# Edge runs renumbered, keys of later groups made within the build, a ring of eight edge loads

### What is the reference?

```python
agg = segment_sum(h[src], dst, N)          # needed 9 times, with different h
deg = segment_sum(ones, dst, N)
# the L1 layers add the edge features first:
agg = segment_sum((h[src] + edge_attr) @ W1.T, dst, N)
# the last stage: 5 steps of a gated unit, each with its own agg
x = layernorm(x + stage(x))                # four times
```

### What does the change do?

- Window w was row w // 5, group w % 5 of the key tables; it is now row w % 125, group w // 125. One gather therefore holds 125 consecutive windows, and each group has row numbers of its own (a sixth set is for the edge features).
- Before the loop only the keys of the first 125 windows and those of the edge features are made. Those of groups 1 to 4 are made in the loop, after blocks 2, 5, 8 and 11. Each block waits for the keys that it needs.
- The two blocks of the program (keys, build) become one, without the join between them. The flag that chooses a general path is computed in the loop and read at its end.
- Blocks have 16 windows instead of 20; there are five PSUM banks for the units instead of six.
- The ring of edge feature loads has 8 runs instead of 6, and their addresses are read four registers at a time.
- In the layers, loads of the weights move from SyncE's queue to ScalarE's, and the store of the inverse degrees goes after three copies instead of eight.

```diff
-BLK = 20
+BLK = 16
-ERING = 6
-LAST_QUAD_AT = 133
+ERING = 8
+LAST_QUAD_AT = 135
+KEYS_AFTER = {2: 1, 5: 2, 8: 3, 11: 4}
...
-        unit_banks = PS[0:4] + PS[6:8]
+        unit_banks = PS[0:4] + PS[6:7]
+        key_bank = PS[7]
...
             def _(sp):
-                load_flag("sp", sp)
+                sp.wait_ge(erows_ready, 1)
                 for j in range(NE):
-                    first = sp.value_load(rows_i[0:1, j:j + 1], min_val=0, max_val=E)
+                    if j % QUAD == 0:
+                        n = min(QUAD, NE - j)
+                        _, firsts = nc.values_load_multi_w_load_instructions(
+                            rows_i[0:1, j:j + n], engines=(mybir.EngineType.SP,), min_val=0, max_val=E)
+                    first = firsts[j % QUAD]
                     if j >= ERING:
                         sp.wait_ge(quad_done, (j - ERING) // QUAD + 1)
...
             def _(dve):
...
+                def keys_of(g):
+                    pairs = got[:, 2 * SLOTS * g:2 * SLOTS * (g + 1)].rearrange("p (e k) -> p e k", k=2)
+                    dve.wait_ge(win_in[g], 16)
+                    if g:
+                        dve.wait_ge(keys_turned, g)
+                    dve.tensor_scalar(tile, pairs[:, :, 0], 1.0 / 128, 0.5 / 128 - 0.5, ALU.mult, ALU.add)
+                    step(dve.tensor_scalar(q, pairs[:, :, 1], bounds[:, g:g + 1], 8.0, ALU.subtract, ALU.min))
+                    step(dve.tensor_scalar(tile, tile, MAGIC, MAGIC, ALU.add, ALU.subtract))
+                    dve.scalar_tensor_tensor(out=mkey_f, in0=tile, scalar=float(W), in1=q,
+                                             op0=ALU.mult, op1=ALU.add).then_inc(keys_ready, 1)
+                    dve.tensor_scalar(q2, q, float(W - 1), 200.0, ALU.subtract, ALU.mult)
+                    step(dve.scalar_tensor_tensor(out=inner, in0=tile, scalar=-128.0, in1=pairs[:, :, 0],
+                                                  op0=ALU.mult, op1=ALU.add))
+                    dve.tensor_tensor(skey_f, q2, inner, ALU.max).then_inc(keys_ready, 1)
+                    step(dve.tensor_scalar(viol[0:B, 2 + g:3 + g], q[:, SLOTS - 1:SLOTS], float(W - 1), None, ALU.is_le))
...
+                count_rows(0)
+                index_rows(0, 1)
+                count_rows(W)
+                index_rows(W, 1)
...
+                dve.wait_ge(row_in[1], 16)
+                count_in_row(W)
+                starts(W, 1)
...
+                dve.tensor_copy(rows_i[0:1, 0:NE], PS[5][0:1, 0:NE]).then_inc(erows_ready, 1)
...
+                dve.wait_ge(cols_in, 32)
+                step(dve.tensor_tensor(ef, ei[:, 0:500], ei[:, 500:1000], ALU.is_gt))
+                step(dve.tensor_reduce(viol[0:100, 0:1], ef, AX_X, ALU.max))
+                keys_of(0)
...
                     if b >= RING:
                         dve.wait_ge(unit_done, BLK // UNIT * (b - RING + 1))
+                    dve.wait_ge(keys_out, 2 * ((min(BLK * (b + 1), NW) - 1) // B) + 2)
...
+                    if b in KEYS_AFTER:
+                        keys_of(KEYS_AFTER[b])
...
             def _(pool):
...
+                indirect(rows[:, 0:B], "dst", row_idx[:, 0:1], row_in[0])
+                indirect(rows[:, B * W:B * (W + 1)], "dst", row_idx[:, W:W + 1], row_in[1])
...
+                indirect(got[:, 0:2 * SLOTS], "edges", start_i[:, 0:1], win_in[0])
+                indirect(got_e, "dst", start_i[:, W:W + 1], erow_in)
...
         def _(sp):
-            for c in range(NC):
+            def double(c):
                 half = chunk_of_adj(c)[:, FULL, :]
                 sp.dma_start(half[64:128, :], half[0:64, :]).then_inc(halves_in[min(c, 1)], 16)
-            for k, (lo, n) in enumerate(((slot["L3_gnn_gru_wih"], 6), (0, slot["L3_gnn_gru_wih"]),
-                                         (slot["L3_gnn_dec_w1"], 2))):
-                sp.dma_start(wT[:, lo:lo + n, :].rearrange("p k o -> p (k o)"),
-                             a["weights"][:, 128 * lo:128 * (lo + n)]).then_inc(weights_in[k], 16)
-            sp.dma_start(conv[:], a["conv"]).then_inc(conv_in, 16)
+            for c in range(3):
+                double(c)
             sp.wait_ge(rdeg_step, 3)
             sp.dma_start(rdegs[0:1, 0:N].rearrange("o (p e) -> (o p) e", p=B), dg[:, 0, :]).then_inc(rdegs_out, 16)
+            for c in range(3, NC):
+                double(c)
```

More of the change, by code:

```diff
@@ L53 @@
 STEPS = 5
-assert NPAD >= N and HC >= NPAD and E % B == 0 and KE * SLOTS <= RUN - B
+assert NPAD >= N and HC >= NPAD and E % B == 0
 WT = ["L1_gnn_W1_0", "L1_gnn_W2_0", "L1_gnn_W3_0", "L1_gnn_W1_1", "L1_gnn_W2_1", "L1_gnn_W3_1",
@@ L124, in gnn_kernel @@
         HOTS = BLK * 128 + BLK * T * W
-        hots = sb("hots", [P, RING * HOTS], F16, build)
-        used = [0]
+        EDGE_ROOM = KE * 128 + 128 + 2 * QUAD * WE
+        hots = sb("hots", [P, RING * HOTS + 2 * EDGE_ROOM], F16, build)
+        used = [T * C0[4] // 2]
         def scratch(parts, cols):
@@ L131, in scratch @@
             used[0] += cols
-            assert 2 * used[0] <= T * NPAD
+            assert used[0] <= T * C0[6] // 2
             return adj[0:parts, 2 * lo:2 * used[0]].bitcast(F32)
@@ L139, in gnn_kernel @@
         zpad = scratch(P, 4)
[L140 to L149, removed]
+        bounds = scratch(B, W + 1)
+        below = scratch(B, ET)
+        tile_n = scratch(B, W + 1)
+        row_idx = scratch(B, W + 1).bitcast(I32)
+        rows = scratch(B, (W + 1) * B).bitcast(I32)
+        before_w = scratch(B, W + 1)
+        start_f = scratch(B, W + 1)
+        start_i = scratch(B, W + 1).bitcast(I32)
         got = scratch(B, W * SLOTS * 2).bitcast(I32)
         got_e = scratch(B, KE * SLOTS).bitcast(I32)
-        srcf, q, q2, tile, inner, skey_f, mkey_f = (scratch(B, W * SLOTS) for _ in range(7))
+        q, q2, tile, inner, skey_f, mkey_f = (scratch(B, SLOTS) for _ in range(6))
         qe = scratch(B, KE * SLOTS)
@@ L198, in low_part @@
                                   msg[:, s0:s0 + k, 0, :], ALU.subtract).then_inc(lo_ready, 1)
+        tail = C0[NC - 1] * T
+        spare = adj[:, tail:T * NPAD].bitcast(F32)
+        efeat = spare[:, 0:ERING * KE * 128].rearrange("p (r i f) -> p r i f", r=ERING, i=KE)
+        assert ERING * KE * 128 <= T * CWS[NC - 1] // 2
+        spare = hots[:, RING * HOTS:RING * HOTS + 2 * EDGE_ROOM].bitcast(F32)
+        at = 0
+        ehot = spare[:, at:at + KE * 128].rearrange("p (i q d) -> p i q d", i=KE, q=QUAD)
@@ new lines, in gnn_kernel @@
+        at += KE * 128
+        erows = spare[:, at:at + 128]
+        at += 128
+        stage, edegs = spare[:, at:at + QUAD * WE], spare[0:1, at + QUAD * WE:at + 2 * QUAD * WE]
+        at += 2 * QUAD * WE
+        assert at == EDGE_ROOM
+        s_hot = [hots[:, r * HOTS:r * HOTS + BLK * 128].rearrange("p (j c i) -> p j c i", c=128, i=2) for r in range(RING)]
+        m_hot = [hots[:, r * HOTS + BLK * 128:(r + 1) * HOTS].rearrange("p (j c i) -> p j c i", c=T * W, i=2)
+                 for r in range(RING)]
@@ new lines, in gnn_kernel @@
+        s_ready, m_ready = sem("s_ready"), sem("m_ready")
+        unit_done, unit_taken = sem("unit_done"), sem("unit_taken")
+        efeat_in = [sem(f"efeat_in{r}") for r in range(ERING)]
+        ehot_ready, quad_done, edeg_done = sem("ehot_ready"), sem("quad_done"), sem("edeg_done")
+        erows_taken, quad_turned, degs_out = sem("erows_taken"), sem("quad_turned"), sem("degs_out")
+        esum_taken, sums_out, tail_free = sem("esum_taken"), sem("sums_out"), sem("tail_free")
+        unit_banks = PS[0:4] + PS[6:7]
@@ new lines, in gnn_kernel, with quad_windows @@
+        key_bank = PS[7]
+        UB = len(unit_banks)
+        quad_unit = [LAST_QUAD_AT * k // (NQ - 1) for k in range(NQ)]
+        quad_at = {u: k for k, u in enumerate(quad_unit)}
+        UD = W * UNIT
+        TAIL_UNIT = C0[NC - 1] // UD
+        FLAG_BLOCK = max(KEYS_AFTER) + 2
+        assert LAST_QUAD_AT + 4 < TAIL_UNIT
+        assert all(BLK * (b + RING) < B * g for b, g in KEYS_AFTER.items())
+        def quad_windows(k):
+            return range(QUAD * k, min(QUAD * (k + 1), NE))
@@ L200, in gnn_kernel, with windows_of, units_of, load_flag @@
+        def windows_of(u):
+            return range(UNIT * u, min(UNIT * (u + 1), NW))
+        def units_of(b):
+            return range(BLK // UNIT * b, min(BLK // UNIT * (b + 1), NU))
+        flags_of = {}
+        keys_flag = sem("keys_flag")
+        def load_flag(name, eng):
+            flags_of[name] = eng.value_load(rows_i[0:1, flag_at:flag_at + 1], min_val=0, max_val=1)
         with nc.Block() as block:
@@ L208, in _ @@
                 sp.dma_start(rdegs[:, N:NPAD], zpad[0:1, 0:NPAD - N]).then_inc(pads_out, 16)
-                sp.wait_ge(pads_out, 32)
[L211 to L245, removed]
@@ new lines, in _ @@
+                sp.wait_ge(erows_ready, 1)
+                for j in range(NE):
+                    if j % QUAD == 0:
[3 more added lines that the diff above has]
```

(174 more changed lines are left out.)

159 lines of the change are left out of this document (32 added, 127 removed).

### Where does the old version spend its time?

The page is one execution under the profiler, slowest core; times in us unless marked ns, Lnnn a source line. Parts: engine busy times, 40 slices in busy tenths (PEclk is TensorE's granted clock), DMA queues, the critical chain, the costliest instruction groups (busy, mean ns, idle before and its releaser), DMA issues.

```text
span 1205.9 us, 18044 instructions
## 1 busy us (share of the span) xinstructions
PE 1065.8 (88%) x7176; PEld 687.5 (57%) x7176; DVE 467.2 (39%) x779; ACT 339.1 (28%) x707; POOL 53.2 (4%) x99
## 2 busy tenths in 40 slices
PE   3466666678998999998999999999999999999998
PEld 2355555555665556656555655655655665565555
DVE  3554454442333333344223233523433333343443
ACT  1244444443543001102101421322322232232252
POOL 4011111110000000000000000000000000000000
PEclk7667776679998999999999999999999999999995
DMA  3356666621101111211001000000000000000011
GB/s 104 92 175 180 172 176 183 175 68 35 35 27 41 41 39 35 62 42 38 14 22 54 6 1 1 1 0 0 0 0 0 0 0 0 0 1 1 1 54 54
DMA packets 36294, 58.16 MB, mean 48 GB/s; under 512 B 6538, under 2 KB 18812, under 8 KB 36228
## 3 DMA queue, kind: packets, MB, share of 16 engines
q1 hardware_dynamic: 32516, 52.73, 15.2%
q0 software_dynamic: 3136, 2.84, 0.8%
q10 hardware_dynamic: 576, 1.68, 0.4%
HBM read 50.40 MB, written 6.43 MB: 47 GB/s over the span
## 4 chain that ended last, share of the span: by engine, by line
PE 72%; DVE 3%; issue 1%; ACT 1%; DMA 1%; SPq 1%; DVEq 0%; ACTq 0%
PE acc L945 23%; PE acc L946 23%; PE g L1087 10%; PE g L955 3%; PE g L973 3%; PE g L964 2%; PE g L1030 2%; PE m L178 1%; PE acc L178 1%; PE acc L943 1%; PE acc L1031 1%; PE g L1066 1%; PE acc L1132 0%; PE g L1060 0%; PE g L1049 0%
## 5 line engine op out<-in xcount | busy, mean ns | idle before, releaser
L945 PE MATMUL acc<-adj,msg 128*128 128x400 f16 (+1 forms) x1728 | 566.5, 330 | 3.1 <-PEq L609 3.1
L946 PE MATMUL acc<-adj,msg 128*128 128x400 f16 (+1 forms) x1728 | 566.3, 330 | 0.0
L945 PEld LDWEIGHTS acc<-adj,msg 128*128 128x128 f16 x1728 | 171.0, 99 | 126.9 <-issue 7.5
L946 PEld LDWEIGHTS acc<-adj,msg 128*128 128x128 f16 x1728 | 169.4, 98 | 128.4 <-issue 18.9
L1087 PE MATMUL g<-chunk,wT 128*128 128x400 f16 (+1 forms) x720 | 131.4, 329 | 0.0
L510 PE MATMUL g<-adj 128*32 128x128 f32 x1000 | 53.3, 373 | 72.2 <-DMA adj<-in_attr_dram 72.2
L1087 PEld LDWEIGHTS g<-chunk,wT 128*128 128x128 f16 x720 | 70.4, 98 | 48.2 <-issue 0.2
L1482 DVE SCALAR_TENSOR_TENSOR chunk<-g,vec,chunk 128x400 f32<-128x400 f32 (+1 forms) x40 | 25.0, 624 | 177.0 <-ACT chunk L1261 177.0
L510 PEld LDWEIGHTS g<-adj 128*32 128x32 f32 x1000 | 41.0, 147 | 78.3 <-issue 78.1
L1168 ACT ACTIVATE chunk<-g 128x400 f32<-128x400 f32 (+1 forms) x40 | 19.8, 496 | 182.7 <-PE g L955 182.5
L1261 ACT ACTIVATE chunk<-g,gbias 128x400 f32<-128x400 f32 (+1 forms) x40 | 23.4, 586 | 151.7 <-PE g L1087 151.7
(11 more groups left out here) (175 smaller groups left out, 1189.8 us busy)
## 6 DMA issues: line engine op xcount, KB each, us to landing
adj<-in_attr_dram SPq DMA_DIRECT2D x125, 256.0 KB, 3.0
chunk<-inverse_degrees SPq DMA_DIRECT2D x28, 200.0 KB, 3.2
x_transposed<-hT SPq DMA_DIRECT2D x14, 200.0 KB, 3.4
chunk<-edge_sums_transposed SPq DMA_DIRECT2D x14, 200.0 KB, 3.5
edge_sums_transposed<-adj POOLq DMA_DIRECT2D x31, 50.0 KB, 2.9
chunk<-x_transposed SPq DMA_DIRECT2D x7, 200.0 KB, 2.4
msg<-x_transposed SPq DMA_DIRECT2D x7, 200.0 KB, 3.6
out_dram<-hT SPq DMA_DIRECT2D x7, 200.0 KB, 1.9
```

The costliest lines, as they stand in the source:

```text
L945: pe.matmul(acc[b][:, 0:CWS[c]], msg[:, s, 0, :], rhs, start=(s == 0), stop=False)
L946: pe.matmul(acc[b][:, 0:CWS[c]], msg[:, s, 1, :], rhs, start=False, stop=False)
```

### How fast was the old version?

| | |
|---|---|
| median of 3 runs | 1206.32 us (1204.14 to 1211.67) |
| profiled execution | 1207.71 us, its span 1205.9 us |
| TensorE busy | 1065.8 us (88%) |
| VectorE, ScalarE busy | 467.2 us (39%), 339.1 us (28%) |
| granted TensorE clock over the span | 0.911 |
| first neighbour matmul of the layers | 259.10 us |

### What was predicted before the run?

Prediction: the adjacency build sets the first 259 us, its loop paced by edge loads waiting for buffers, no engine full. Sum: 1206 - 58 (loop) - 16 (start) - 3 (weights) + 4 (keys in loop) = about 1133 us, range 1102 to 1168.

### What happened to the run time?

New time over old: 0.9443, so faster.

The changed kernel takes 1142.41 us (median of 4 runs, 1138.42 to 1145.9) against 1207.8 us before: a ratio of 0.9443, 95% interval 0.9415 to 0.947.

A forecast was written before the change was run, and what follows sets the result against it.

The forecast's parts named there:

- Waits on the loads as the bound: Build loop: it runs at the pace of the edge-feature loads; TensorE waits for them ahead of the edge matmuls, 1.99 us at 71.38.
- the 53.4 us should mostly go: Build loop, loading queue: its 30 waits for matmuls to free buffers, 53.4 us, mostly vanish with eight runs.
- 4.5 us a quad and 54 us net in the loop (58 less 4 for the keys): Build loop: quads go from 6.3 to 4.5 us, 32 quads give back about 58 us; four key makings cost perhaps 4 us.
- the transfers (3.7 us): Build loop, next bound: DMA at full share needs about 3.7 us per quad of four loads (1.05 MB).
- TensorE (3.8 us): Build loop, next bound: TensorE's share of 0.61 in today's 6.3 us a quad is 3.8 us.
- in-order waits: Build loop: the reason given for taking 4.5 us a quad, above the bounds of 3.7 and 3.8 us.
- Four registers per load "shorten issue behind that": Build loop, queue of edge loads: four registers per load shorten issue, behind the ring's gain; no size of its own.
- The start, 16 us, with the loop at about 30 us: Ahead of the build loop: no sorted-order scan or four wider counts, only the first 125 keys; loop starts near 30, 16 us earlier.
- Weights from another queue, 3 us: Layers: sending weights from another queue ahead of the inverse degrees gives about 3 us.

### Why was the prediction right in the whole, and where a step was off?

The main cause of the 65 us is the ring of eight edge loads. The loop of the build consumes the runs of edge features four at a time (a quad). With six buffers two of the next four could be fetched only after the matmuls of the quad before had ended, so each quad cost a round trip of release, issue, landing and matmuls: 6.16 us in the mean. With eight buffers alone put into the kernel before (and blocks of 16 windows to make room) it took 1154.07 us in one run against 1203.49 us, 49.4 us less, and the quads went at 4.55 us. Most of the rest is the earlier start, since only the first keys (the numbers from which the one-hot tables are made) are computed ahead of the loop. The forecast was 1133 us (1102 to 1168); measured were 1142.41 us, so 65.4 of the 73 us forecast.

- **Waits on the loads as the bound.** Read rightly: TensorE's waits for them fell from 72.2 to 1.0 us, and with the ring put back to 6 they returned as 55.8 us and the kernel took 1161.81 us. The waits of the loading queue itself, of which the prediction said that the 53.4 us should mostly go, stayed at 41.5 us; that costs nothing where the queue is ahead.
- **4.5 us a quad and 54 us net in the loop (58 less 4 for the keys).** From the first one-hot table to the first neighbour matmul the loop gave back 52.4 us, but only 47.4 us of that lie between the quads (6.16 to 4.63 us); 4.2 us come from edge matmuls that find their first loads landed, which the prediction did not count here. So that the term fits so closely is partly luck. The reason was right only in part. The prediction named the transfers (3.7 us) and TensorE (3.8 us) as next bounds and added "in-order waits" without naming one. It was the store of a quad's degrees, 0.4 KB, whose only buffer ScalarE may refill when the store has landed: with two such buffers the quads went at 4.09 us, nearer to those 3.7 to 3.8 us, and the kernel took 1123.83 us. In the kernel before this round trip was hidden under the longer one of the loads: ScalarE waited there 109.5 us for the quad's matmuls ahead of that copy and not for the store. TensorE's share was overrated: from 34 to 181 us it is busy 102.6 us for nearly the same matmuls that took 124.2 us from 46 to 245 us before, as the granted clock rose from 0.68 to 0.85.
- **Four registers per load "shorten issue behind that".** Off as a gain. They do shorten issue, from 1.09 us between loads to 0.52 us within a four, but with the ring of 8 single register loads made no difference (1136.81 us, ratio 0.9434 against 0.9443). With four at a time the loads land in 3.8 us instead of 3.1 and the degree store in 3.6 us instead of 2.9, and that store sets the pace. The four registers count only with the ring of 6, where a register load lies on the round trip: 1183.27 us with single loads, 1161.81 us with four at a time. The two gains do not add up.
- **The start, 16 us, with the loop at about 30 us.** The first one-hot table started at 33.74 instead of 45.54, so this term was mis-sized: 11.8 us. Only at the first edge matmuls (36.73 instead of 52.70) is the gain 16.0 us, as their loads go out 28.6 us earlier. VectorE idled 9.98 us until 25.76 for the row gathers of the later groups of windows, whose counts stand ahead of the first group's keys in its program, so these keys began at 30.64 although their own gather needs none of that. Putting those counts behind the first keys was not run. Making all keys ahead of the loop moved its start by 8.8 us, three quarters of this term, and made it 2.65 us shorter (the keys in the loop had been put at 4 us); in the whole kernel (1144.05 us) that did not show clearly.
- **Weights from another queue, 3 us.** Measured 1.4 us for all that follows the build, inside the spread of the profiles (5.3 us). The store of the inverse degrees came 6.04 us after the first neighbour matmul instead of 7.46, because it waited for its own input: the load of the degrees landed 3.5 us after that matmul instead of 1.8, and VectorE's last step on them took 1.35 us instead of 0.19.

The 0.4 KB store took 2.7 us from the start of its issue to its landing in the median before (46 to 180 us) and 3.6 us after; the 50 KB store of the sums took 2.9 and 3.2 us. Between two degree stores shown in time, 3.81 us for issue (0.52 us) and landing and 0.68 us for the copies on ScalarE make the 4.49 us of the round trip. The Trainium skill, "DMA: Bandwidth & Descriptors", section "Anatomy of one DMA — SWDGE (gpsimd) path", gives a DMA a fixed part of about 2.0 us, most of it the confirmation that the last byte has landed. The trace agrees that this time depends little on size, 0.4 KB and 50 KB landing within 0.4 us of each other, but not that it is a constant 2.0 us: 2.7 to 3.6 us were measured, and these decide.

### What carries over to other kernels?

A ring of loads needs a whole group ahead of the one in use: where work takes four buffers at a time, six buffers leave a round trip in each group, and eight take it out. When the longest round trip of a loop goes, look at once for the next one that it covered, however small its transfer: a single buffer behind a store costs the store's whole landing time per round. And two savings on one chain need not add: once the ring had taken the register loads off the round trip, making them cheaper gave nothing, as sending the loads in fours also made the loads and the degree store land later.

### What did the runs show of the hardware that was not expected?

- How long a 0.4 KB store to memory takes to land followed the way in which the loads beside it were sent, and not the bandwidth: with eight buffers and loads sent four at a time 0.52 us apart it took 3.6 us (median) while the core moved 237 GB/s, with the same loads sent one by one about 1.09 us apart 2.9 us at 238 GB/s, with six buffers and four at a time 2.5 us at 201 GB/s, and in the kernel before 2.7 us at 175 GB/s. The 256 KB loads took 3.8, 3.1, 2.9 and 3.0 us. Why the loads' sending delays the store was not run further.
- Loads left SyncE about 1.09 us apart with a register load ahead of each. With one register load for four they left 0.52 us apart within the four, and a whole four with its register load took 3.44 us where no wait for buffers stood between (86.87 to 90.31 us), 0.86 us a load.
- The same 32 edge matmuls take 1.93 us where the granted clock is 0.50 (1.2 GHz; 36.73 us) and 1.08 us where it is 1.00 (2.4 GHz; 40.41 us). From 46 to 176 us the mean granted clock was 0.68 where TensorE waited 72.2 us for its loads in the loop, 0.74 with 67.8 us, 0.77 with 55.8 us, 0.85 with 42.0 us and 0.87 to 0.90 with 36.3 us and less. So the shorter waits went together with shorter matmuls; no run changed the clock by itself.
